# A graph block whose TensorE no longer multiplies fillers in the head

## The edit

The filler operand, the helper that multiplies fillers, and its four calls (10, 13, 9 and 3 products) are taken out. All else is as it was, the waits among it.

```diff
-        filler = two_i[:].rearrange("p b c -> p (b c)").bitcast(BF16)[:, 0:D]
...
-            def keep_busy(products):
-                for _ in range(products):
-                    nc.tensor.matmul(bank[:, 5, :], ident[:], filler, start=True, stop=True)
-
             pe.wait_ge(ident_ready, 2)
-            keep_busy(10)
-
             pe.wait_ge(ones_ready, 1)
             for i, column in ((0, 0), (1, 4)):
                 pe.wait_ge(wgt_stat, (KC + 1, KC + 4)[i])
                 nc.tensor.matmul(bank[:, i, 0:1], mean_w[:], wmv[:, column:column + 1], start=True,
                                  stop=True).then_inc(wgt_avg, 1)
-            keep_busy(13)
             transpose_x(0, 0)
-            keep_busy(9)
             pe.wait_ge(wgt_done_act, 1)
             support_product(0, 0, second_half=True)
             transpose_x(0, 1)
-            keep_busy(3)
```

## What the kernel has to compute

```python
# x: 2048 x 512, adj: 2048 x 2048, weight: 512 x 512, all float32
h = relu(layernorm(x))
# layer 1
weight_q = _weight_quant((weight - mean(weight)) / std(weight), wgt_alpha, 3)
xq = _act_quant(h, act_alpha, 4)
support = relu(matmul(xq / act_delta, weight_q / wgt_delta) * act_delta * wgt_delta)
support_q = _act_quant(support, act_alpha2, 4)
x = x + matmul(adj / s, support_q / support_delta) * s * support_delta
# layer 2
h = relu(layernorm(x))
a = (adj + adj.T) * 0.5 + eye
dinv = sum(a, axis=1) ** -0.5
x = x + (1e-8 * ones) @ (dinv[:, None] * a * dinv[None, :]) @ h   # written y = Coefficient2 @ adj; y @ x
```

## Where the time went without the edit

| what | before |
|---|---|
| median of 3 runs | 489.32 us (488.46 to 489.56) |
| the profiled execution's own time | 488.7 us |
| its span in the profile | 486.9 us |
| TensorE products busy | 476.3 us, 98% of the span |
| VectorE, ScalarE, GpSimd busy | 349.3, 245.8, 86.9 us |
| mean granted TensorE clock | 0.992 |
| chain that ended last, by engine | TensorE 92%, DMA 3%, others 1% or less each |

### One profiled run, no edit

How to read it: one execution, slowest core, us unless ns; L and a number is a source line. 1 busy time by engine, 2 the same in 40 slices (tenths; PEclk the granted TensorE clock), 3 DMA queues, 4 the chain that set the end, 5 groups by cost and what they waited for, 6 DMA issues and landing times.

```text
span 486.9 us, 6517 instructions
## 1 busy us (share of the span) xinstructions
PE 476.3 (98%) x2113; PEld 378.7 (78%) x2119; DVE 349.3 (72%) x495; ACT 245.8 (50%) x388; POOL 86.9 (18%) x155
## 2 busy tenths in 40 slices
PE   5999999999999999999999999999999999999996
PEld 2466667878888888888888888888888888887885
DVE  5889886556878986565667774539978968747784
ACT  3687786776589645641132222116676333344430
POOL 3664530022320130000000000002600200700300
PEclk8899999999999999999999999999999999999999
DMA  8968568999999456555665566646993797999954
GB/s 260 353 207 312 193 202 238 292 365 274 301 328 302 173 193 209 202 173 185 208 207 176 177 210 204 221 141 161 209 256 105 200 255 256 215 247 322 273 112 153
DMA packets 45687, 110.40 MB, mean 227 GB/s; under 512 B 4192, under 2 KB 6240, under 8 KB 45664
## 3 DMA queue, kind: packets, MB, share of 16 engines
q1 hardware_dynamic: 38992, 97.27, 60.3%
q0 software_dynamic: 6528, 12.58, 14.5%
q10 hardware_dynamic: 144, 0.26, 0.1%
HBM read 105.91 MB, written 4.19 MB: 226 GB/s over the span
## 4 chain that ended last, share of the span: by engine, by line
PE 92%; DMA 3%; DVE 1%; POOL 1%; ACT 1%; issue 0%; SPq 0%; DVEq 0%; ACTq 0%; POOLq 0%
PE bank L1370 60%; PE bank L1455 28%; PE bank L1341 2%; DMA stage_a<-in_adj_t 2%; PE bank L1381 2%; DMA wgt<-in_weight 1%; PE bank L1330 1%; DVE w_lo L930 1%; ACT w_hi L638 0%; POOL w_lo L464 0%; SPq L310 0%; DVE bn L785 0%; POOL rstd L438 0%; DVE wst L962 0%; ACT sup L564 0%
## 5 line engine op out<-in xcount | busy, mean ns | idle before, releaser
L1370 PE MATMUL bank<-moving,w_hi 128*128 (+1 forms) x768 | 259.6, 392 | 0.5 <-DVEq L857 0.5
L1370 PE MATMUL bank<-moving,w_lo 128*128 (+1 forms) x512 | 199.6, 390 | 0.0
L1370 PEld LDWEIGHTS bank<-moving,w_hi 128*128 128x128 f32 x768 | 144.2, 188 | 33.4 <-issue 1.0
L851 DVE TENSOR_TENSOR w_lo<-stage_t,w_hi 128x640 fp32r<-128x640 f32 (+2 forms) x76 | 76.6, 1007 | 82.4 <-ACT w_hi L587 82.0
L587 ACT ACTIVATE w_hi<-stage_t 128x640 fp32r<-128x640 f32 (+2 forms) x78 | 68.8, 881 | 125.6 <-PE bank L1370 122.8
L1370 PEld LDWEIGHTS bank<-moving,w_lo 128*128 128x128 f32 x512 | 96.2, 188 | 18.7
L1455 PE MATMUL bank<-w_hi,moving 128*128 128x512 f32 x304 | 93.8, 390 | 0.1
L1455 PEld LDWEIGHTS bank<-w_hi,moving 128*128 128x128 f32 x304 | 56.8, 188 | 12.6 <-DVE w_lo L930 1.0
L1455 PE MATMUL bank<-w_lo,moving 128*128 128x512 f32 x152 | 59.2, 389 | 0.0
L1455 PE MATMUL bank<-third_hi,moving 128*128 128x512 f32 x144 | 44.3, 389 | 0.0
L494 POOL DMA_DIRECT2D stage_a<-in_adj_t x8 | 9.9, 1242 | 181.4 <-DMA stage_a<-in_adj_t 157.6
(11 more groups left out here) (120 smaller groups left out, 452.4 us busy)
## 6 DMA issues: line engine op xcount, KB each, us to landing
stage_t<-in_adj_t SPq DMA_DIRECT2D x38, 512.0 KB, 3.8
stage_a<-in_adj SPq DMA_DIRECT2D x30, 512.0 KB, 4.8
stage_a<-in_adj_t SPq DMA_DIRECT2D x28, 512.0 KB, 8.3
stage_t<-in_adj_t SPq DMA_DIRECT2D x32, 320.0 KB, 4.9
stage_a<-in_adj SPq DMA_DIRECT2D x16, 448.0 KB, 5.5
stage_t<-in_adj_t SPq DMA_DIRECT2D x16, 384.0 KB, 5.6
stage_a<-in_adj SPq DMA_DIRECT2D x16, 384.0 KB, 5.2
stage_t<-in_adj_t POOLq DMA_DIRECT2D x12, 512.0 KB, 12.6
```

Source lines behind the costliest of these rows:

```text
L851: nc.vector.tensor_tensor(w_lo[:, j % 2, first:cols], from_transpose(c, n, j)[:, first:cols], w_hi[:, j % 2, first:cols].bitcast(F32), ALU ...
L1370: mm = nc.tensor.matmul(bank[:, t % BANKS, :], w[:, i * P:(i + 1) * P], mov, start=(first and m == 0), stop=(last and m == len(passes) - 1))
```

## Timing with the edit

Run time stayed within half a per cent, up by 0.21%.

The kernel after the change took 490.16 us in the median of 20 runs (489.14 to 492.46), the kernel before 489.3 us (488.22 to 490.49): ratio 1.0021, 95% interval 1.0013 to 1.0028. The profiled execution after took 489.93 us with a span of 488.0 us; before it was 488.7 us with 486.9 us.

What follows compares the result with a forecast made beforehand. TensorE, busy 98% of the span, was taken to bound the kernel. 489.3 us plus 2.8 us for the low clock, less 0.5 us earlier support and 0.5 us absorbed wait, gave 491.1 us, range 489.4 to 492.8.

Steps and rivals of the forecast that it cites:

- slower by over 0.2%: Whole kernel against the kernel before: the outcome thought most likely, chance 0.66; within 0.2% had 0.27, faster 0.07.
- The cost of the low clock: TensorE's head: without fillers the 5.65 us of unbroken work at 1.2 GHz falls on real products, costing half, 2.8 us.
- The wait that absorbs some of it: TensorE before the step beginning at 25.36 us: its 0.47 us wait for GpSimd's low part absorbs 0.5 us of delay.
- The earlier support: TensorE's support product started at 17.55 us: without fillers its end comes about 0.5 us earlier, a gain.
- VectorE waits for nothing here that TensorE makes: Head, before the first support product: VectorE's half of the weights, done at 17.23 us, does not depend on TensorE.
- All that follows moves with it: After the step beginning at 25.36 us: all is bound by TensorE, so the 1.8 us delay carries to the end.

## Review

### Why the prediction was right, and too large

The forecast was 491.1 us, 1.8 us slower, because the stretch at TensorE's lower clock would fall on real products. The direction and the mechanism held; the size was off by half: measured were 0.9 us, ratio 1.0021 (1.0013 to 1.0028). That the time came out slower by over 0.2%, as was thought most likely, is in part luck: the interval reaches to both sides of that bound, and the same kernel timed again had a ratio of 1.0007 (0.9994 to 1.0020).

**The cause.** Without products in the head, TensorE multiplied its first dense real work at 1.2 GHz: after the change the 512-column products of the first adjacency step started every 0.43 us until 24.4 us, and every 0.23 us before the change. That this is what the change costs rests on four comparisons. With seventeen fillers put only where TensorE waits, so that the real work keeps its early operands and only the clock is up, the kernel took 489.49 us (ratio to before 0.9999, 0.9991 to 1.0008). With thirty-five products of one column instead of the fillers, which keep the number of instructions but not the clock, it took 489.82 us (1.0016, 1.0003 to 1.0028). With the first transposes held back by a wait and no fillers it took 490.13 us (1.0016, 1.0004 to 1.0027). And with GpSimd's split of the second weights started later, so that it cannot meet VectorE's quantisation, the kernel without fillers was still 0.69 us slower in the mean than the one with seventeen (95% interval 0.25 to 1.11). So neither the order of the operands nor the number of instructions brings the time back; products that raise the clock do. The Trainium skill, "TensorE: Matmul & The Clock Gate", section "What's actually happening", says that the slow clock is the default and that activity releases it; the trace agrees, with 0.43 us for a product of the same shape that took 0.22 us after 24.4 us.

**The cost of the low clock, forecast 2.8 us.** It was taken as half of the 5.65 us of the thirteen fillers that stood before the first transposes. From the second support product to the next transposes the stretch took 5.07 us instead of 2.72, a loss of 2.35 us: 0.45 us less than forecast. The 5.65 us was no constant of the kernel either: in a second profile of it the same thirteen took 2.97 us.

**The wait that absorbs some of it, forecast 0.5 us.** TensorE's idle time before the second adjacency step was 0.47 us, but the stretch from the transposes to that step shrank by 0.84 us (2.73 to 1.89). The idle column counts from the modelled end of the last product; the room was larger than it.

**The earlier support, forecast 0.5 us.** The second support product did begin 0.55 us earlier in the profiled pair, 0.29 us of that only because the weights landed earlier in that execution. With the other two terms, 2.35 less 0.84, it makes 0.96 us at the second step, where the forecast had 1.8 us. As a gain of the early operands it did not show. Starting earlier put VectorE's quantisation of the second support tile beside GpSimd's split: 2.08 us instead of 0.43, and the signal for the second step stands behind it. With the clock up and early operands (the seventeen fillers in the gaps) TensorE waited 0.90 us for that signal, and the kernel took no less time than before the change. The forecast said that VectorE waits for nothing here that TensorE makes; it missed that VectorE's own operation could take longer. The Trainium skill, "GPSIMD Engine Reference", section "1. Specifications", has in its table that GpSimd's SBUF interfaces are shared with VectorE, with contention for some of VectorE's instructions; these rows agree, 0.43 us alone and 1.93 to 2.08 us beside the split, though no row shows whether this instruction is one of those that the table names.

**"All that follows moves with it."** The forecast's last step, that the delay of the second step is carried to the end, held for the profiled pair and failed for the executions in which the quantisation collides with the split. In the pair the second step was 0.96 us later, the third 0.69 us, the span 1.1 us. But counted from VectorE's first use of the weights' mean, and in the collided profiles alone, the second step came after 17.4 to 18.2 us at the low clock and after 17.1 us at the high one, and the third after 22.2 to 22.6 us in both. The timelines show why: after the change TensorE had no idle time between the two steps, and with the clock up it waited there for operands that stand behind the collided quantisation; the later of the two decides. A second profile of the unchanged kernel before collided as well (1.93 us), so at least some of its executions never had the time that the forecast saw lost.

**What stays open.** How the low clock reaches the end in the collided executions is not shown. Their profiles lose its delay again by the third step, and yet the medians differ by 0.2 to 1.0 us. Some of the rest has a place. The gap where TensorE's loop goes round is 0.25 us longer after the change, and the time of an execution outside its span was 1.94 us in the mean of the 20 executions after the change, against 1.79 us for the kernel before in later runs; but the kernel with one-column products had neither and was slower all the same. Near the end, between about 430 and 449 us, the chain that ended last passes in five of the ten profiles through a transfer of adjacency columns of 11.7 to 12.4 us, and TensorE waited 0.91 us behind it in one of them and 0.20 us in another, so single profiles can differ by that much at their end. What the collision alone is worth is not settled: with the split started later and seventeen fillers the kernel took 488.62 us (0.9994, 0.9983 to 1.0004), and without fillers 489.63 us (1.0001, 0.9990 to 1.0013), and both intervals include 1. The unchanged kernel before, timed again, had a ratio of 1.0009 (0.9998 to 1.0020), so the size of the change is known to about a tenth of a per cent, which is half of it.

### What to carry to other kernels

In this kernel products that nobody reads pay where the first dense real work would otherwise begin at TensorE's low clock, and only those shortly ahead of that work: the ten at the start of the program bought nothing (489.13 us without them), seventeen in waiting gaps did as much as thirty-five. Before crediting an operand that comes earlier, look at which operations of VectorE and GpSimd it makes run side by side, and in which queue the signal stands. One profile of a head of 30 us is one draw: take a second before building a sum on a wait of half a microsecond.

### What was not expected of the hardware

The granted clock read 1.00 from 20 to 24 us while 512-column products took 0.43 us each; in these traces a clock that has been low since the start of the program shows only in the spacing of products. The Trainium skill, "TensorE: Matmul & The Clock Gate", section "Seeing it yourself", warns that the trace events of this clock have been observed to be unreliable; the reading of 1.00 beside 0.43 us fits that warning.

The point at which the clock rises moves from execution to execution of one kernel: the thirteen fillers took 5.65 us in one profile of the kernel before and 2.97 us in another.

In each of the seven profiles in which VectorE's quantisation began during GpSimd's split, it ended 0.28 to 0.29 us after the split did, whenever it had begun; in the three others it took 0.43 us.

The first time round TensorE's loop had a gap of 0.41 to 0.48 us in four profiles without any added products and of 0.19 to 0.23 us in six with them, one-column products included. In the kernels without added products the time of an execution less its span was 1.7 to 4.1 us, 1.98 us in the mean of 56 runs; with any added products it stayed at 1.7 to 1.9 us. What does this was not tried further.
